# Spare TensorE work gathered at every second unit, weighings in pairs, and a range check moved to the inverses

## The edit

Three things. The table of spare work puts the pieces at odd units only, more of them in one go. Where there is spare work at the odd unit, the two units of a pair are weighed back to back at the even unit before it, and nothing is weighed at the odd one. The check that the sums of the exponentials are in range is made after their reciprocals are taken, with the bounds inverted, and the reciprocals start two steps earlier. Some pieces also move later: `qk` 11 from units 84 to 86 to units 89 and 91, `fold` 0 from 88 to 91 to 93 to 97, and `out` for the first chunk from 68 to 71 to 79 and 81.

```diff
-    (("qk", 3), (5, 5, 5, 6, 6, 6)),
-    (("v", 1, 0), (8, 8, 8, 8, 9, 9, 10, 10)),
...
-    (("turn", 2, 1), (13, 13, 14, 14)),
-    (("qk", 4), (16, 16, 17, 17, 18, 18)),
...
-    (("out", 0, 0, 0), (68, 69)),
-    (("out", 0, 0, 1), (70, 71)),
-    (("v", 2, 1), (72, 72, 72, 73, 73, 73, 74, 74)),
-    (("v", 3, 1), (75, 75, 75, 76, 76, 76, 77, 77)),
...
-    (("qk", 11), (84, 84, 85, 85, 86, 86)),
-    (("fold", 0), (88, 89, 90, 91)),
-    (("fold", 1), (101, 102, 103, 104)),
...
-    (("ffn", 0), (119, 120, 120, 121)),
-    (("ffn", 1), (122, 122, 123, 124)),
+    (("v", 1, 0), (5, 5, 5, 5, 7, 7, 7, 7)),
+    (("qk", 3), (9, 9, 9, 11, 11, 11)),
...
+    (("turn", 2, 1), (15,) * 4),
+    (("qk", 4), (17, 17, 17, 19, 19, 19)),
...
+    (("v", 2, 1), (69, 69, 69, 69, 71, 71, 71, 71)),
+    (("v", 3, 1), (73, 73, 73, 73, 75, 75, 75, 75)),
+    (("out", 0, 0, 0), (79, 79)),
+    (("out", 0, 0, 1), (81, 81)),
...
+    (("qk", 11), (89, 89, 89, 91, 91, 91)),
+    (("fold", 0), (93, 95, 97, 97)),
+    (("fold", 1), (101, 103, 105, 105)),
...
+    (("ffn", 0), (117, 117, 119, 119)),
+    (("ffn", 1), (121, 121, 123, 123)),
...
+LAG = 4
+PAIRED = frozenset(after - 1 for _, at in SPARE_WORK for after in at if after > LAG)
+LAST_WEIGHED = {120: 123, 121: 124, 122: 125, 123: 126, 124: 126, 125: 127}
...
-SHUFFLE_AT, JOIN_AT, CHECK_AT = 1, 2, (3, 4)
-INVERT_AT, SCALE_AT = ((5, 6, 7, 8), (5, 6, 7, 8), (5, 5, 6, 6)), (9, 9, 7)
+SHUFFLE_AT, JOIN_AT = 1, 2
+INVERT_AT, SCALE_AT = ((3, 4, 5, 6), (5, 6, 7, 8), (3, 4, 4, 5)), (8, 15, 6)
+CHECK_AT = ((9, 10), (16, 17), (9, 10))
...
-WRITE_GUARD_AT = 55
+WRITE_GUARD_AT = 54
...
-F_STATS_AT, F_NORMALISE_AT, TAIL_JOIN_AT, WORST_AT = 112, 114, 119, 124
+F_STATS_AT, F_NORMALISE_AT, TAIL_JOIN_AT, WORST_AT = 110, 112, 119, 124
...
-def lag(u):
-
-    return 4 if u < 104 else 3 if u < 123 else 2
-
-
 def weighed_at(u):
-    return u + lag(u)
+
+    if u in LAST_WEIGHED:
+        return LAST_WEIGHED[u]
+    both = u - u % 2 + LAG
+    return both if both in PAIRED else u + LAG
...
 def masked_at(u):
 
-    return weighed_at(u) - (2 if u > 1 and lag(u) > 2 else 1)
+    return min(u + 2, weighed_at(u) - 1) if u > 1 else weighed_at(u) - 1
...
-                if r == CHECK_AT[0]:
-                    if p == 0:
-                        dve.wait_ge(pool_set, POOL_SET["fine"])
-                    settled(dve.scalar_tensor_tensor(out=fine[:], in0=inverse[:], scalar=LEAST_SUM, in1=fine[:],
-                                                     op0=ALU.is_ge, op1=ALU.mult))
-                if r == CHECK_AT[1]:
...
+                if r == CHECK_AT[p][0]:
+                    if p == 0:
+                        dve.wait_ge(pool_set, POOL_SET["fine"])
+                    settled(dve.scalar_tensor_tensor(out=fine[:], in0=inverse[:], scalar=1.0 / MOST_SUM, in1=fine[:],
+                                                     op0=ALU.is_ge, op1=ALU.mult))
+                if r == CHECK_AT[p][1]:
+                    settled(dve.scalar_tensor_tensor(out=fine[:], in0=inverse[:], scalar=1.0 / LEAST_SUM, in1=fine[:],
+                                                     op0=ALU.is_le, op1=ALU.mult))
```

More of the change, by code:

```diff
@@ L118 @@
     (("qk", 2), (3,) * 6),
-    (("qk", 3), (5, 5, 5, 6, 6, 6)),
-    (("v", 1, 0), (8, 8, 8, 8, 9, 9, 10, 10)),
-    (("turn", 2, 0), (12,) * 4),
-    (("turn", 2, 1), (13, 13, 14, 14)),
-    (("qk", 4), (16, 16, 17, 17, 18, 18)),
-    (("turn", 3, 0), (20, 20, 21, 21)),
-    (("turn", 3, 1), (22, 22, 23, 23)),
[7 rows of a table removed]
-    (("norms", 1), (52, 52)),
[3 rows of a table removed]
-    (("out", 0, 0, 0), (68, 69)),
-    (("out", 0, 0, 1), (70, 71)),
-    (("v", 2, 1), (72, 72, 72, 73, 73, 73, 74, 74)),
-    (("v", 3, 1), (75, 75, 75, 76, 76, 76, 77, 77)),
-    (("out", 1, 0, 0), (79, 80)),
-    (("out", 1, 0, 1), (81, 82)),
-    (("qk", 11), (84, 84, 85, 85, 86, 86)),
-    (("fold", 0), (88, 89, 90, 91)),
-    (("fold", 1), (101, 102, 103, 104)),
[L146 to L149, removed]
-    (("ffn", 0), (119, 120, 120, 121)),
-    (("ffn", 1), (122, 122, 123, 124)),
+    (("v", 1, 0), (5, 5, 5, 5, 7, 7, 7, 7)),
+    (("qk", 3), (9, 9, 9, 11, 11, 11)),
+    (("turn", 2, 0), (13,) * 4),
+    (("turn", 2, 1), (15,) * 4),
+    (("qk", 4), (17, 17, 17, 19, 19, 19)),
+    (("turn", 3, 0), (21,) * 4),
+    (("turn", 3, 1), (23,) * 4),
[6 rows of a table added]
+    (("norms", 1), (51, 51)),
[6 rows of a table added]
+    (("out", 0, 0, 0), (79, 79)),
+    (("out", 0, 0, 1), (81, 81)),
+    (("out", 1, 0, 0), (85, 85)),
+    (("out", 1, 0, 1), (87, 87)),
+    (("qk", 11), (89, 89, 89, 91, 91, 91)),
+    (("fold", 0), (93, 95, 97, 97)),
+    (("fold", 1), (101, 103, 105, 105)),
+    (("out", 0, 1, 0), (107, 107)),
+    (("out", 0, 1, 1), (109, 109)),
+    (("f_turn", 0), (113,) * 4),
+    (("f_turn", 1), (115,) * 4),
+    (("ffn", 0), (117, 117, 119, 119)),
+    (("ffn", 1), (121, 121, 123, 123)),
 )
@@ L959, in scale_pass @@
                     join(inverse[:], shuffled[:, 0], shuffled[:, 1])
-                if r == CHECK_AT[0]:
-                    if p == 0:
-                        dve.wait_ge(pool_set, POOL_SET["fine"])
-                    settled(dve.scalar_tensor_tensor(out=fine[:], in0=inverse[:], scalar=LEAST_SUM, in1=fine[:],
-                                                     op0=ALU.is_ge, op1=ALU.mult))
-                if r == CHECK_AT[1]:
-                    settled(dve.scalar_tensor_tensor(out=fine[:], in0=inverse[:], scalar=MOST_SUM, in1=fine[:],
-                                                     op0=ALU.is_le, op1=ALU.mult))
                 for quarter, at in enumerate(INVERT_AT[p]):
```

## What the kernel has to compute

```python
def layer(x):                                   # x: (4, 2048, 256)
    qkv = einsum('bse,fe->bsf', layernorm(x), in_proj_weight) + in_proj_bias
    q, k, v = split(qkv, 3)                     # 16 heads of 16
    scores = einsum('bhqd,bhkd->bhqk', q * 0.25, k)
    scores = where((j <= i) & (j >= i - 16), -inf, scores)
    ctx = softmax(scores) @ v
    x = x + ctx @ out_proj_weight.T + out_proj_bias
    h = layernorm(x) @ weight @ aux_weight1 @ aux_weight2
    return x + tanh(h + bias)
```

## Where the time went without the edit

| what | value |
|---|---|
| time, median of 3 | 297.57 us |
| span of the profiled execution (slowest core) | 296.6 us |
| TensorE matmul busy | 280.4 us (95%), 2069 instructions |
| ScalarE busy | 258.3 us (87%) |
| VectorE busy | 171.9 us (58%) |
| GpSimd busy | 20.2 us (7%) |
| exponentials, first start to last start | 21.7 to 274.3 us, shortest 1018 ns |
| chain that ended last, by engine | PE 71%; ACT 11%; DVE 6%; DMA 4%; issue 4% |
| qs<-parts, 18 DMAs, median from issue to landing | 2.6 us |
| granted TensorE clock, mean of the eight cores | 0.995 to 0.998 |

### Profiler output for the unedited kernel

How to read it: one execution, slowest core, us unless ns; L and a number is a source line. 1 busy time by engine, 2 the same in 40 slices (tenths; PEclk the granted TensorE clock), 3 DMA queues, 4 the chain that set the end, 5 groups by cost and what they waited for, 6 DMA issues and landing times.

```text
span 296.6 us, 5370 instructions; the slowest of 8 cores (295.1 to 296.6 us)
## 1 busy us (share of the span) xinstructions
PE 280.4 (95%) x2069; PEld 85.7 (29%) x2069; DVE 171.9 (58%) x375; ACT 258.3 (87%) x293; POOL 20.2 (7%) x70
## 2 busy tenths in 40 slices
PE   8887999999999999998999999999999998999982
PEld 8553132122233212221112332122122222222651
DVE  6898897573632164399669663330469644461481
ACT  3489999999999999999899999999999999879321
POOL 7010121000000011000000000000000010000070
PEclk9999999999999999999999999999999999999999
DMA  4762125010150010101021000010000000000004
GB/s 115 158 218 54 54 63 172 0 53 2 54 144 2 0 44 21 45 2 55 2 71 35 2 0 3 0 54 3 0 2 0 2 0 2 0 0 2 0 19 133
DMA packets 12983, 11.78 MB, mean 40 GB/s; under 512 B 1860, under 2 KB 12944, under 8 KB 12952
## 3 DMA queue, kind: packets, MB, share of 16 engines
q1 hardware_dynamic: 12536, 11.11, 12.8%
q10 hardware_dynamic: 416, 0.26, 0.3%
HBM read 5.77 MB, written 1.57 MB: 25 GB/s over the span
## 4 chain that ended last, share of the span: by engine, by line
PE 71%; ACT 11%; DVE 6%; DMA 4%; issue 4%; SPq 2%; POOL 0%; DVEq 0%
PE banks L1410 33%; PE banks L1386 18%; ACT probs L1282 11%; PE banks L1448 5%; PE banks L1462 4%; DMA xin<-in_x 2%; PE banks L1485 2%; SPq L591 2%; PE banks L1477 2%; DMA q_parts<-parts 2%; PE banks L1491 2%; DVE inverse L971 1%; PE banks L1437 1%; PE banks L1596 1%; PE banks L1549 1%
## 5 line engine op out<-in xcount | busy, mean ns | idle before, releaser
L1282 ACT ACTIVATE probs<-banks 128x1024 f32<-128x1024 f32 x256 | 242.1, 1044 | 12.0 <-PE banks L1386 9.2
L1410 PE MATMUL banks<-probs,vs 128*32 128x512 f32 x1024 | 135.8, 604 | 0.5 <-ACT probs L1282 0.5
L1386 PE MATMUL banks<-qs,ks 49*128 49x512 f16 x512 | 80.0, 382 | 3.0 <-DMA qs<-guard 0.9
L1410 PEld LDWEIGHTS banks<-probs,vs 128*32 128x32 f32 x1024 | 20.6, 108 | 52.4 <-ACT probs L1282 29.0
L1386 PEld LDWEIGHTS banks<-qs,ks 49*128 49x128 f16 x512 | 16.2, 94 | 63.0 <-ACT probs L1282 38.0
L922 DVE TENSOR_TENSOR probs<-probs,allowed 128x576 f32<-128x576 f32 (+2 forms) x36 | 24.2, 680 | 12.8 <-ACT probs L1282 12.6
L870 DVE TENSOR_SCALAR qk_f<-banks,bias_qk 128x512 f32<-128x512 f32 x10 | 7.5, 751 | 23.3 <-PE banks L1448 23.3
L1448 PE MATMUL banks<-xt,ws 128*128 128x512 f16 x60 | 17.6, 384 | 1.3 <-issue 1.3
L882 DVE SCALAR_TENSOR_TENSOR vs<-banks,bias_v 128x128 f32<-128x128 f32 x32 | 7.1, 284 | 19.0 <-PE banks L1462 19.0
L1462 PEld LDWEIGHTS banks<-ws,xt 128*128 128x128 f16 x192 | 10.9, 98 | 18.9 <-issue 15.9
L1462 PE MATMUL banks<-ws,xt 128*128 128x128 f16 x192 | 14.9, 221 | 0.0
(11 more groups left out here) (183 smaller groups left out, 209.2 us busy)
## 6 DMA issues: line engine op xcount, KB each, us to landing
ks<-parts SPq DMA_DIRECT2D x42, 64.0 KB, 2.6
xin<-in_x SPq DMA_DIRECT2D x5, 512.0 KB, 6.4
qs<-parts SPq DMA_DIRECT2D x18, 64.0 KB, 2.6
w_qkv<-in_w_qkv_t SPq DMA_DIRECT2D x3, 256.0 KB, 6.4
out<-xin SPq DMA_DIRECT2D x4, 128.0 KB, 2.4
out<-xin SPq DMA_DIRECT2D x1, 512.0 KB, 3.2
xin<-in_x SPq DMA_DIRECT2D x1, 256.0 KB, 6.0
xin<-in_x ACTq DMA_DIRECT2D x1, 256.0 KB, 6.4
```

Source lines behind the costliest of these rows:

```text
L1282: act.activation(probs[:, u % RING, 2 * slot:2 * slot + 2].rearrange("p c q -> p (c q)"), score_banks(2 * u + slot).rearrange("p c q -> p ...
L1386: last = pe.matmul(score_banks(slot)[:, e], ks[rows, pair, kb * P:(kb + 1) * P], qs[rows, pair, qc * CHUNK:(qc + 1) * CHUNK], start=True, ...
L1410: last = pe.matmul(banks[32 * c:32 * c + 32, out_bank(g)], vs[:, kb, at:at + 2 * HD], probs[:, u % RING, c], start=begin, stop=end)
```

## Timing with the edit

New time over old: 0.9741, so faster.

The kernel after takes 290.37 us (median) against 297.54 us before in the same comparison: ratio 0.9741, 95% interval 0.9712 to 0.9771, so 7.2 us faster. The profiled execution has a span of 288.3 us on its slowest core, before 296.6.

A forecast was written before the change was run, and what follows sets the result against it. TensorE's order was taken to set the pace wherever there is spare work, with ScalarE almost equally full: 297.6 us less 8 for TensorE's work, plus 1 for the wait and 0.5 for bursts, about 291; predicted 291.0, range 288.0 to 294.5.

The forecast's parts named there:

- TensorE and ScalarE are nearly equally full, and TensorE is late wherever there is spare work: Unit loop: with two projection matmuls TensorE takes 2.07 us from score to score, against 1.89 for ScalarE's two exponentials.
- ScalarE's pace at 3.8 for a pair: Unit loop: a pair with three projection matmuls takes TensorE about 3.7 us, under ScalarE's 3.8.
- the cap of the gain: Unit loop: the gain can't exceed what ScalarE idles before exponentials, 12.0 us less the start.
- The second weighing in a run is 0.13 us cheaper, a visit of spare work about 0.1 dearer, 8 us in all: TensorE: 0.13 us saved 55 times, 7 us; spare work visited about 57 times, not 89, 3 us more; 8 taken.
- 1.5 us for all that it would lose: Unit loop losses: 1 us for the wait at the last queries' rows and 0.5 us for bursts.
- A pair of weighings delays the next score by nearly three exponentials: Unit loop: two weighings in a run hold back the next score, leaving ScalarE some idle time, 0.5 us for bursts.
- the way to a slower kernel at 299 us: Bursts starve ScalarE 0.1 us in 55 pairs, masks and late rows hold TensorE several us more; slower 0.07.
- The last chunk of queries comes too late: TensorE waits 2 us, ScalarE starves for 1: Unit 96 needs rows of `qk` 11, which ends at unit 91: TensorE waits some 2 us, ScalarE starves about 1.
- the 9.3 us from VectorE's copy to the rows: Behind the last piece of `qk` 11: VectorE's start, SyncE's issuing and 2.6 us landing; units 92 to 95 last about 7.5.
- The moved check leaves the path alone, VectorE has slack: Range check on VectorE: moving it does not affect the path, since VectorE has slack; no time counted.
- Transposes, value projections and feed-forward pieces stay above ScalarE's pace: Unit loop: with these kinds of spare work TensorE still takes longer than ScalarE, which leaves some idle time.

## Afterwards

### Why the prediction was right, and which steps of it were not

The kernel became 7.2 us faster (297.5 to 290.4, ratio 0.9741, interval 0.9712 to 0.9771); 291.0 had been forecast, with 288.0 to 294.5 as the range. The main cause is that TensorE goes from one kind of matmul to another (scores, weighings, 128 x 128 spare work) 85 times less, and each such change costs it 0.10 to 0.11 us. That was shown by a run that left everything in its unit and only put the second score between the two weighings of a pair: 112 changes more, and 302.7 us in place of 290.4.

- **TensorE and ScalarE are nearly equally full, and TensorE is late wherever there is spare work.** Right. Before, a unit with two projection matmuls held TensorE 2.07 us against 1.84 for two exponentials; after, a pair of units lasts 3.69 us, against the 3.63 in which ScalarE starts four exponentials when their scores wait for it, so TensorE is late still, by 0.06. The prediction put ScalarE's pace at 3.8 for a pair, from its busy time, and its idle time of 12.0 us as the cap of the gain. Busy time holds small delays as well: it fell from 242.1 to 238.3 us, beside the idle time, which fell from 12.0 to 8.7.
- **The second weighing in a run is 0.13 us cheaper, a visit of spare work about 0.1 dearer, 8 us in all.** The mechanism held; the term was put too low. The prediction's own rows give 0.15 for the second weighing (1.00 less 0.85), and its parts, 7 and 3 us, make 10, of which it took 8 without saying why. Measured were 0.15 for the second weighing (1.85 for two, 1.00 for one), 0.10 for a visit (0.76 for three matmuls, 0.53 for two), and 0.11 on average in the run with a score between, of which 0.10 is TensorE's work and the rest waits. Between the first and the last exponential TensorE's busy time fell by 10.2 us, from 246.0 to 235.8, and its idle time rose by 2.8, from 6.6 to 9.4. That is the 7.4 us by which this stretch became shorter. The four largest waits of the kernel after are 6.0 us in all, mostly for VectorE to empty a bank and for rows to land; the prediction had 1.5 us for all that it would lose. The Trainium skill, "TensorEngine Tiling (Array Packing)", section "Key Properties", says that changing the tiling mode drains the engine. The three kinds here are cut differently in the rows (49 rows of the array, 32 columns of it, all of it), and the trace agrees with a cost at each change; no run here tells a drain from another reason for it.
- **The gain needs both parts.** This the prediction did not say; it added two savings. With the new table and the moved check alone the kernel took 295.9 us, 1.9 less than before, and that gain lay in the last 16 units: up to there it was 0.8 us behind the kernel before. The kernel with all the changes gained 5.1 us up to there and 2.3 in the last 16 units, of which 1.1 are two waits of TensorE that are gone. With 48 pairs alone, and spare work still at even units, it took 309.5, 11.7 more. The parts are not a sum.
- **A pair of weighings delays the next score by nearly three exponentials.** Right, and decisive. With the spare work one unit earlier, behind the weighings, the kernel took 323.1 us although it has 54 fewer changes still. From the slot set free to the exponential behind the weighings are then 3.42 us, and the three exponentials that ScalarE has left end after 2.76. In the kernel after it is 2.66 us; with the exponential of 1.02 ahead of it that is 3.68 in each pair, next to TensorE's own 3.69. The prediction had this as idle time of 0.5 us and as the way to a slower kernel at 299 us; it did not see that the arrangement fits with about 0.01 us to spare, and that 0.76 us more in the loop costs 33.
- **The last chunk of queries comes too late: TensorE waits 2 us, ScalarE starves for 1.** The wait came, but 0.53 us on TensorE, and ScalarE idled 0.39 us (up to 207.02), behind the two weighings that came next. The mis-sized term is the 9.3 us from VectorE's copy to the rows. It was 7.75 (196.45 to 204.20). I had added a landing of 2.6 us to the end of the queue's work, when the last of six DMAs is issued some 0.6 us before that end (3.80 / 6), and had taken one case of 4.54 us of issuing, where this time it took 3.80. Two waits that I did not forecast were larger, for keys at unit 8 (1.2 us) and queries at unit 16 (1.0 us), with ScalarE idle 0.68 and 0.28 us at the first exponential behind each.
- **The moved check leaves the path alone, VectorE has slack.** Wrong, if by little. Alone it made the kernel 0.7 us faster (ratio 0.997, interval 0.9954 to 0.9985). VectorE has slack on average (58% busy), but a reciprocal of 0.95 us stood ahead of the emptying of a bank that TensorE wanted; with it out of the way TensorE's wait there went from 1.30 to 0.82 us and ScalarE's gap from 0.95 to 0.47.
- **Transposes, value projections and feed-forward pieces stay above ScalarE's pace.** Half right by the 3.69 us of a common pair. A pair with value projections lasts 3.70 us (94.80 to 98.50) and one with transposes 3.69 (46.83 to 50.52), the same as with projections. The f32 feed-forward is above it, 3.99, with 0.22 us of ScalarE idle in a pair (rows below), and so is a pair with four f32 matmuls of the weight products, 3.99 as well (221.32 to 225.31) with the same 0.22 at 225.74:

```profile
248.90 0.61 PE L1391 MATMUL banks<-qs,ks 49*128 49x512 f16 x4
...
249.33 3.77 ACT L1287 ACTIVATE probs<-banks 128x1024 f32<-128x1024 f32 x4 [0.22 <-PE banks L1391]
...
249.44 1.13 PE L1496 MATMUL banks<-w_ffn,qk_f 128*128 128x256 f32 x4
...
252.89 0.60 PE L1391 MATMUL banks<-qs,ks 49*128 49x512 f16 x4
```

That the number came out within 0.7 us is in part luck: the saving was put too low (8 us, measured 10.2) and the wait for the last queries too high, while the waits for VectorE and for the early rows were left out, and these errors offset each other.

### What to carry to other kernels

Count the places where TensorE changes its kind of matmul, price one from the distance between starts (a run of n against a run of n + 1), and gather work of one kind until the loop through the other engine no longer closes. Then work that loop out in full, from the slot set free, through all that stands before the next score, to the start of the consumer: here a loop of 2.66 us just fits and the kernel is 7 us faster than before, and with 3.42 it is 25 us slower. An engine that is 58% busy can still hold up the one bank that is wanted, so its order is looked at, not its share.

### What the runs showed that I had not expected

Both engines of a two-engine pipeline can idle by the same amount in each round, 0.67 us on ScalarE and 0.69 on TensorE in each pair of 4.44 us, with neither of them full. This was the kernel with the spare work behind the two weighings of the even unit. The three projection matmuls (0.76 us) moved one unit later, out of that loop, bring the pair from 4.44 to 3.69 us, almost their whole time, whereas each engine's busy share (85% and 80% in that kernel) names neither as the limit. Whether more than three score slots would do the same is not shown: no run had them.
